# Attention stacks in fp32r of 48 rows, even heads on partitions 0-63 and odd heads on 64-127

## The edit

The digits become two of fp32r (hi, lo), and a head's stack has three products, 48 rows, with the same two rows for the maximum behind them. Even heads lie on partitions 0 to 49, odd heads on 64 to 113, in the same columns. The four units of a slot are issued two at a time, one of each half (`r`), in the order maxima of half 1, scores of half 0, maxima of half 0, scores of half 1. The step for the middle digit is gone from ScalarE, VectorE and GpSimd. Each stack is still written by six DMAs, each of 64 partitions of float32 instead of 128 of bf16; a quarter's maxima are written by four DMAs instead of two. The values of two slots are multiplied in two runs of two chunks instead of one of four.

```diff
-KPARTS = ("hi", "hi", "mid", "hi", "lo", "mid")
-QPARTS = ("hi", "mid", "hi", "lo", "hi", "mid")
-PART = {"hi": 0, "mid": 1, "lo": 2}
+KPARTS = ("hi", "hi", "lo")
+QPARTS = ("hi", "lo", "hi")
+PART = {"hi": 0, "lo": 1}
 STACK = len(KPARTS) * HD
 MROWS = 2
+
+
+SIDES, SIDE = 2, P // 2
+assert STACK + MROWS <= SIDE
 
 
 PAIRS = H // 2
 SLOTS = B * 2 * PAIRS
 LAG = 6
-VALUES_AT = {1: (0, 1, 2, 3)}
 PR_RING = 3
 UNITS = 4
+VALUES_AT = {2: (0, 1), 4: (2, 3)}
...
-ROWS, POOL_ROWS = range(len(KPARTS)), {0: (0, 2, 4), 1: (3, 5)}
+ROWS, POOL_ROWS = range(len(KPARTS) * SIDES), {0: (1, 3, 5), 1: (4, 5)}
...
-    return UNITS * (2 * PAIRS * b + PAIRS * j + PAIRS + LAG + 1) + 1
+    return UNITS * (2 * PAIRS * b + PAIRS * j + PAIRS + LAG) + FFN_LATER
...
-        parts = sb("parts", [P, 2, 3, S], BF16)
-        qs = sb("qs", [STACK + MROWS, B, H, S], BF16)
-        ks = sb("ks", [STACK + MROWS, B, H, S], BF16)
-        one = sb("one", [MROWS, S], BF16)
+        parts = sb("parts", [P, 2, 2, S], F32R)
+        qs = sb("qs", [P, B, PAIRS, S], F32R)
+        ks = sb("ks", [P, B, PAIRS, S], F32R)
         mx = sb("mx", [P, 2, 2, HC])
-        mneg = sb("mneg", [HC, 2, MROWS, HALF], BF16)
+        mneg = sb("mneg", [HC, 2, MROWS, HALF], F32R)
...
-            for part, ready, n in (("hi", part_st, 1), ("mid", part_st, 2), ("lo", left_st, 2)):
-                for t in rows:
+            for part, ready in (("hi", part_st), ("lo", left_st)):
+                for n in rows:
+                    t, r = divmod(n, SIDES)
                     if kind[t] == part:
-                        eng.wait_ge(ready[m], n)
-                        eng.dma_start(dst[HD * t:HD * (t + 1), b, HC * c:HC * (c + 1), tokens(m)],
-                                      parts[:, buf, PART[part], cols]).then_inc(done[m], 16)
+                        eng.wait_ge(ready[m], 1)
+                        eng.dma_start(dst[SIDE * r + HD * t:SIDE * r + HD * (t + 1), b, GROUP * c:GROUP * (c + 1),
+                                          tokens(m)].bitcast(F32), parts[r::SIDES, buf, PART[part], cols].bitcast(F32)
+                                      ).then_inc(done[m], 16)
...
-                for k in range(MROWS):
-                    sp.dma_start(qs[STACK + k:STACK + k + 1, b, HC * c:HC * (c + 1),
-                                    HALF * j:HALF * (j + 1)], mneg[:, q % 2, k, :]
-                                 ).then_inc(mrow_in[q], 16)
+                for r in range(SIDES):
+                    for k in range(MROWS):
+                        row = SIDE * r + STACK + k
+                        sp.dma_start(qs[row:row + 1, b, GROUP * c:GROUP * (c + 1), HALF * j:HALF * (j + 1)].bitcast(F32),
+                                     mneg[GROUP * r:GROUP * (r + 1), q % 2, k, :].bitcast(F32)).then_inc(mrow_in[q], 16)
...
-                nc.gpsimd.tensor_tensor(z, r, part[:, 0, :], ALU.subtract).then_inc(left_st[m], 1)
-                pool.wait_ge(part_st[m], 2)
-                nc.gpsimd.tensor_tensor(part[:, 2, :], z, part[:, 1, :], ALU.subtract).then_inc(left_st[m], 1)
+                nc.gpsimd.tensor_tensor(part[:, LO, :], r, part[:, HI, :].bitcast(F32),
+                                        ALU.subtract).then_inc(left_st[m], 1)
...
             def exp(i, k):
 
-                act.wait_ge(s_mm, UNITS * i + k + 1)
                 if i >= PR_RING:
                     act.wait_ge(pv_mm, (i - PR_RING) // 2 + 1)
-                nc.scalar.activation(pr[:, i % PR_RING, k % 2, 2 * (k // 2):2 * (k // 2) + 2, :],
-                                     ps_s[:, k % 2, :, :], ACT.Exp,
-                                     scale=float(HD) ** -0.5).then_inc(exp_st, 1)
+                for r in range(SIDES):
+                    act.wait_ge(s_mm, UNITS * i + SIDES * k + r + 1)
+                    nc.scalar.activation(pr[:, i % PR_RING, r, 2 * k:2 * k + 2, :], ps_s[:, r, :, :], ACT.Exp,
+                                         scale=float(HD) ** -0.5).then_inc(exp_st, 1)
 
             def store_o(g):
                 b, j, own = g // 8, g // 4 % 2, g % 4
...
-            def middle_part(m):
-                act.wait_ge(left_st[m], 1)
-                buf, cols = place(m)
-                copy(parts[:, buf, 1, cols], rem[:, buf, cols]).then_inc(part_st[m], 1)
...
-                nc.vector.tensor_tensor(rem[:, buf, cols], rope[:, buf, cols], parts[:, buf, 0, cols],
+                nc.vector.tensor_tensor(parts[:, buf, LO, cols], rope[:, buf, cols],
+                                        parts[:, buf, HI, cols].bitcast(F32),
                                         ALU.subtract).then_inc(left_st[m], 1)
 
-            def low_part(m):
-                dve.wait_ge(part_st[m], 2)
-                buf, cols = place(m)
-                nc.vector.tensor_tensor(parts[:, buf, 2, cols], rem[:, buf, cols], parts[:, buf, 1, cols],
-                                        ALU.subtract).then_inc(left_st[m], 1)
-
             def maximum(i, k):
 
                 b, j, p = slot(i)
-                dve.wait_ge(m_mm, UNITS * i + k + 1)
-                h = 2 * p + k // 2
-                nc.vector.tensor_reduce(mx[:, h // HC, k % 2, h % HC:h % HC + 1], ps_m[:, k % 2, :],
-                                        AX_X, ALU.max).then_inc(mx_st, 1)
...
-            def scores(i, k):
+            def scores(i, k, r):
 
                 b, j, p = slot(i)
-                h = 2 * p + k % 2
-                if i == 0 and k == 0:
-                    pe.wait_ge(one_in, 16)
-                if p % GROUP == 0 and k == 0:
-                    pe.wait_ge(mrow_in[4 * b + 2 * j + p // GROUP], 16 * MROWS)
-                e = UNITS * i + k
-                if e >= 2:
-                    pe.wait_ge(exp_st, e - 1)
-                rows = slice(0, STACK + MROWS)
+                rows = slice(SIDE * r, SIDE * r + STACK + MROWS)
+                if (i, k, r) == (0, 0, 0):
+                    pe.wait_ge(one_in, 16 * SIDES)
+                if p % GROUP == 0 and (k, r) == (0, 0):
+                    pe.wait_ge(mrow_in[4 * b + 2 * j + p // GROUP], 16 * SIDES * MROWS)
+                e = UNITS * i + SIDES * k + r
+                if e >= SIDES:
+                    pe.wait_ge(exp_st, e - SIDES + 1)
                 for c in range(2):
-                    ins = mm(ps_s[:, k % 2, c, :], ks[rows, b, h, tok(2 * (k // 2) + c)],
-                             qs[rows, b, h, HALF * j:HALF * (j + 1)], c == 0, c == 1)
+                    ins = mm(ps_s[:, r, c, :], ks[rows, b, p, tok(2 * k + c)],
+                             qs[rows, b, p, HALF * j:HALF * (j + 1)], c == 0, c == 1)
                 ins.then_inc(s_mm, 1)
 
-            def max_scores(i, k):
+            def max_scores(i, k, r):
 
                 b, j, p = slot(i)
-                h = 2 * p + k // 2
-                if p % GROUP == 0 and k == 0:
+                rows = slice(SIDE * r, SIDE * r + STACK)
+                if p % GROUP == 0 and (k, r) == (0, SIDES - 1):
                     for m in NEEDS.get((b, j, p // GROUP), ()):
                         stacked(pe, m)
-                e = UNITS * i + k
-                if e >= 2:
-                    pe.wait_ge(mx_st, e - 1)
-                rows = slice(0, STACK)
-                mm(ps_m[:, k % 2, :], qs[rows, b, h, tok(2 * j + k % 2)], ks[rows, b, h, :]).then_inc(m_mm, 1)
+                e = UNITS * i + SIDES * k + SIDES - 1 - r
+                if e >= SIDES:
+                    pe.wait_ge(mx_st, e - SIDES + 1)
+                mm(ps_m[:, r, :], qs[rows, b, p, tok(2 * j + k)], ks[rows, b, p, :]).then_inc(m_mm, 1)
...
-                i, k = u // UNITS, u % UNITS
-                if 0 <= i - LAG < SLOTS:
-                    scores(i - LAG, k)
-                if 0 <= i < SLOTS:
-                    max_scores(i, k)
+                i, k = u // UNITS, u % UNITS // SIDES
+                for r in range(SIDES if u % SIDES == 0 else 0):
+                    if 0 <= i < SLOTS:
+                        max_scores(i, k, SIDES - 1 - r)
+                    if 0 <= i - LAG < SLOTS:
+                        scores(i - LAG, k, r)
                 for g in range(SLOTS // 2):
-                    for c in VALUES_AT.get(u - UNITS * (2 * g + 1 + LAG + 1), ()):
+                    for c in VALUES_AT.get(u - UNITS * (2 * g + 1 + LAG), ()):
                         values(g, c)
```

More of the change, by code:

```diff
@@ L107 @@
 STACK_AT = (22, 33, 39, 50, 58, 67)
-QK_READ, ROTATE, HIGH, MIDDLE = PIECES["qk"], PIECES["qk"] + 2, PIECES["qk"] + 7, PIECES["qk"] + 9
+QK_READ, ROTATE, HIGH = PIECES["qk"], PIECES["qk"] + 2, PIECES["qk"] + 7
 LAST = (B - 1, 1)
+FFN_LATER = 5
 PROLOGUE_WARM = (9, 29)
 def ffn_at(b, j):
-    return UNITS * (2 * PAIRS * b + PAIRS * j + PAIRS + LAG + 1) + 1
+    return UNITS * (2 * PAIRS * b + PAIRS * j + PAIRS + LAG) + FFN_LATER
 def maxima_at(q):
@@ L281, in build @@
         one_in = sem("one_in")
-        one_st = sem("one_st")
         idn_in = sem("idn_in")
@@ L412, in max_rows @@
                 was_emptied(sp, ("maxima", q))
```

(46 more changed lines are left out.)

## What the kernel has to compute

```python
# x: (16, 512, 256); H = 16, HD = 16
q, k, v = (heads(x @ w.T) for w in (w_q, w_k, w_v))
q, k = rope(q), rope(k)
att = softmax(einsum('bqhd,bkhd->bhqk', q, k) / sqrt(HD))
x = layernorm(x + einsum('bhqk,bkhd->bqhd', att, v).reshape(b, s, H * HD) @ w_o.T)
base = x @ W_base + b_base
h = relu(einsum('btd,ndh->nbth', x, W_enc) + b_enc)           # 8 experts
recon = einsum('nbth,nhd->nbtd', h, W_dec) + b_dec
top1 = argmin(mean((recon - x) ** 2, axis=(2, 3)), axis=0)    # one expert per sequence
mid = relu(x @ W_down[top1] + b_down[top1])
x = layernorm(x + base + mid @ W_up[top1] + b_up[top1])
```

## The kernel as it stood

| | |
|---|---|
| time, median of 3 runs | 229.56 us (229.32 to 229.72) |
| profiled execution, slowest core's span | 227.3 us (cores 223.6 to 227.3) |
| TensorE busy | 199.4 us, 88% |
| TensorE weight loads busy | 135.3 us, 60% |
| VectorE busy | 144.4 us, 64% |
| ScalarE busy | 121.9 us, 54% |
| GpSimd busy | 62.4 us, 27% |
| share of the chain that ended last | TensorE 63%, VectorE 14%, DMA 8%, ScalarE 5%, issue 4% |
| mean granted TensorE clock, slowest core | 0.944 |

### Profiler output for the unedited kernel

The page is one execution under the profiler, slowest core; times in us unless marked ns, Lnnn a source line. Parts: engine busy times, 40 slices in busy tenths (PEclk is TensorE's granted clock), DMA queues, the critical chain, the costliest instruction groups (busy, mean ns, idle before and its releaser), DMA issues.

```text
span 227.3 us, 4251 instructions; the slowest of 8 cores (223.6 to 227.3 us)
## 1 busy us (share of the span) xinstructions
PE 199.4 (88%) x1573; PEld 135.3 (60%) x1574; DVE 144.4 (64%) x327; ACT 121.9 (54%) x261; POOL 62.4 (27%) x76
## 2 busy tenths in 40 slices
PE   7896595599999799899999999999998989999990
PEld 2552491476754344564467856459666755999870
DVE  3696368346776966888873598885495440258345
ACT  2246135324888887785554647567564688203110
POOL 2147417707366865550100000100000110012003
PEclk9999678576999999999699999999999999999998
DMA  6949968120018959749600000000000001000102
GB/s 103 277 116 125 240 133 131 13 71 1 1 44 130 221 89 116 82 73 150 107 1 3 0 2 4 0 4 0 1 3 1 3 0 49 0 0 4 46 0 92
DMA packets 16088, 13.86 MB, mean 61 GB/s; under 512 B 3666, under 2 KB 14867, under 8 KB 16003
## 3 DMA queue, kind: packets, MB, share of 16 engines
q1 hardware_dynamic: 15588, 12.09, 30.3%
q0 software_dynamic: 480, 1.51, 3.0%
HBM read 6.12 MB, written 1.05 MB: 32 GB/s over the span
## 4 chain that ended last, share of the span: by engine, by line
PE 63%; DVE 14%; DMA 8%; ACT 5%; issue 4%; SPq 2%; POOL 1%; DVEq 0%; ACTq 0%
PE work L1058 25%; PE ps_o L1058 13%; PE ps_s L1058 11%; PE ps_m L1058 11%; DVE mx L798 5%; DMA ks<-parts 5%; ACT pr L569 3%; DMA trig<-sinT 3%; PE work L1176 1%; DVE x L875 1%; ACT parts L562 1%; DVE xraw L926 1%; POOL rstd L523 1%; SPq L377 1%; DVE bn L860 1%
## 5 line engine op out<-in xcount | busy, mean ns | idle before, releaser
L798 DVE TENSOR_REDUCE mx<-ps_m 128x1 f32<-128x512 f32 x128 | 85.7, 687 | 44.4 <-PE ps_m L1058 43.1
L569 ACT ACTIVATE pr<-ps_s 128x512 f32<-128x512 f32 x128 | 74.7, 599 | 43.0 <-PE ps_s L1058 41.9
L1058 PE MATMUL ps_m<-ks,qs 96*128 96x512 bf16 x128 | 52.5, 411 | 12.3 <-DMA ks<-parts 9.2
L1058 PE MATMUL ps_s<-qs,ks 98*128 98x256 bf16 x256 | 50.7, 282 | 3.7 <-ACT pr L569 3.3
L523 POOL TENSOR_TENSOR rstd<-ve,mhalf 128x1 f32<-128x1 f32 x16 | 8.5, 550 | 113.6 <-DVE ve L870 113.6
L1058 PEld LDWEIGHTS ps_s<-qs,ks 98*128 98x128 bf16 x256 | 18.2, 100 | 24.2 <-ACT pr L569 11.7
L1058 PE MATMUL ps_o<-pr,vs 128*17 128x256 f32 x512 | 30.7, 380 | 0.0
L1058 PE MATMUL work<-xt,wqkv 128*128 128x512 f32 (+1 forms) x60 | 26.3, 503 | 2.0 <-ACT xt L562 1.4
L1058 PEld LDWEIGHTS ps_m<-ks,qs 96*128 96x128 bf16 x128 | 13.2, 103 | 20.7 <-issue 9.9
L1058 PEld LDWEIGHTS ps_o<-pr,vs 128*17 128x17 f32 x512 | 13.4, 97 | 14.3 <-issue 4.8
L1058 PE MATMUL work<-x1T,wenc 128*128 128x256 f32 x96 | 17.3, 307 | 0.0
(11 more groups left out here) (134 smaller groups left out, 250.7 us busy)
## 6 DMA issues: line engine op xcount, KB each, us to landing
ks<-parts SPq DMA_DIRECT2D x22, 128.0 KB, 4.9
qs<-parts SPq DMA_DIRECT2D x12, 128.0 KB, 5.0
qs<-parts SPq DMA_DIRECT2D x21, 64.0 KB, 2.7
xraw<-xT SPq DMA_DIRECT2D x4, 256.0 KB, 5.0
x<-x SPq DMA_DIRECT2D x1, 1024.0 KB, 7.6
out<-x SPq DMA_DIRECT2D x4, 256.0 KB, 2.2
turning<-wup SPq DMA_DIRECT2D x1, 520.0 KB
x<-encT POOLq DMA_DIRECT2D x1, 512.0 KB, 7.7
```

Of the source, the lines that this page charges most:

```text
L569: nc.scalar.activation(pr[:, i % PR_RING, k % 2, 2 * (k // 2):2 * (k // 2) + 2, :], ps_s[:, k % 2, :, :], ACT.Exp, scale=float(HD) ** -0.5 ...
L798: nc.vector.tensor_reduce(mx[:, h // HC, k % 2, h % HC:h % HC + 1], ps_m[:, k % 2, :], AX_X, ALU.max).then_inc(mx_st, 1)
L1058: return nc.tensor.matmul(dst, lhsT, rhs, start=first, stop=last, skip_group_check=True)
```

## On the chip

Slower: a run takes 8.5% more time than it did.

The changed kernel takes 250.81 us (248.24 to 252.20) against 229.54 us before, a ratio of 1.085 with an interval of 1.079 to 1.091. Its profiled execution took 248.24 us; the slowest core spans 246.4 us. Two of its four runs (251.82 and 252.20 us) were slow ones, so the ratio compares the mean of the other two, 249.0 us, with 229.5 us: a loss of 19.5 us, where the medians of all runs differ by 21.3.

What follows compares the result with a forecast made beforehand. TensorE was taken to bound the kernel between 60 and 195 us. From 229.6 us, 14 us came off for the array and 2 us ahead of the loop, giving 213.6; the prediction was 213.5 us, range 205 to 223.

Steps and rivals of the forecast that it cites:

- milder case: In the loop: VectorE becomes the limit and TensorE's clock falls in the waits, stopping the gain near 222 us.
- smaller bursts of values: In the loop: values in smaller bursts should leave fewer gaps for the two readers; no size given.
- The gain on the array: Scores and maxima in the loop: opposite halves stream together, saving 0.3 us per two units, from a range of 0.10 to 0.44.
- 52 groups: Two-unit groups in slots with both scores and maxima, forecast to gain 16 us; 24 groups of one kind perhaps 3 more.
- share for VectorE: In the loop: VectorE can't follow below about 83% of today's time, so 14 of the 19 us were counted.
- The slower case that was priced: In the loop: halves don't overlap, a fifth of 0.78 us of loads is bare; adds 8 us, near 236; slower 0.12.
- The stretch ahead of the loop: Before the loop: dropping the middle digit takes copies and a subtraction off the paths to both stacks, 2 us together.

## Afterwards

### Why the forecast of a gain was wrong

**The main cause, and the step that failed.** The forecast took 14 us off for the array and put nothing into its sum for TensorE's clock; a falling clock was only to stop the gain, near 222 us. In fact the changed kernel, 8.5% or 19.5 us slower, was granted the lower clock, 1.2 GHz, for 59 instead of 23 us of the span on die 0, which is worth up to 18 us. The stacks of 48 and 50 rows bring this. With only the order of the change, on stacks of 96 rows, TensorE was busy for 36.1 of 40 us between 100 and 140 us and had a clock of 0.96; in the changed kernel, busy for 36.0 us, it had 0.79. And with 48 rows instead of 96 in the maxima matmuls of the kernel before, in bf16 and in the old order, the time went from 228.7 to 273.1 us and the clock from 0.95 to 0.84; 48 rows in the scores as well gave 296.8 us and 0.78.

How the rows act is not shown. One such matmul between taller ones leaves about 0.10 us bare on either side, which the busy time does not show, and these gaps alone are worth up to 26 of the 44 us of that run. The other part is the clock, and whether it answers to the rows or to the gaps is open. Nor is low the rule with 48 rows: one core of that run had 0.52 from 60 to 100 us and 1.00 from 160 to 180 us.

The Trainium skill, "TensorE: Matmul & The Clock Gate", Part 1, says that the gate follows how busy the engine has been. By that rule alone an engine that is busy for 40 of 40 us would have been granted its full clock. On the core with 0.52 it was not, as long as busy is read as the busy time of the profile.

**Waits for VectorE have a share.** The prediction had them as its milder case. In the changed kernel the clock falls where TensorE has just been partly idle, as at 120 us (busy for 2.49 of 4 us) and at 156 us (2.20 of 4 us). With VectorE's maxima over half the keys, which takes 33 us of work off it, the kernel took 244.5 us at the median (238.6 at the lowest) instead of 250.8. But idle time alone does not do it. That kernel was idle for under 10 us between 60 and 200 us and the clock of a core still fell 3 to 8 times, where with 96-row stacks in the new order it was idle for 11 us and fell once or twice. The price of this case, 222 us, was far off.

**The second cause is the order.** Issuing maxima and scores of two units together and the values in two runs, with bf16 and 96 rows kept, took 235.7 us against 228.8, 3.1% more, with die medians of the clock of 0.949 and 0.943. The waits of the maxima's weight loads for VectorE rose from 8.6 to 14.4 us. The prediction expected smaller bursts of values to leave fewer gaps, which is refuted for the order as a whole; the values were not moved by themselves.

**The gain on the array, forecast at 0.3 us for two units.** The mechanism was right: matmuls on opposite halves start 0.01 us apart, and a group of two units that took 0.98 us with 96 rows takes 0.68. The prediction left out the change of height, 0.10 us bare ahead of the group and as much behind it, which 96-row groups have only ahead of values. What is left is 0.20 us where values follow and 0.04 us where fp32r products follow. If both are equally frequent, that is some 6 us over 52 groups instead of 16 (an estimate). Some 2 us of it went into more idle time, 12 to 14 us between 60 and 200 us, where the 96-row stacks in the same order had 11. The prediction's share for VectorE, 14 of 19 us, was not worked out: 16.03 of 20 us is 80%, and 83% only against TensorE's 19.16. The Trainium skill, "TensorE: Matmul & The Clock Gate", Part 3, says that a weight load overlaps matmuls in flight only if they are on other row groups. That fits the bare 0.10 us of the half-height group behind a matmul on all rows, but not the 96-row loads, which stood behind such matmuls without a gap.

**The slower case that was priced.** The prediction put 236 us on halves that don't overlap and loads that stand bare. The halves did overlap. When they were kept from it, with all rows on one half, the kernel took 302.3 us, at a clock of 0.76, so this price was far too low as well.

**The stretch ahead of the loop, forecast at 2 us.** The first maxima matmul came 1.1 us earlier and that of the second stack 1.5 us, on the slowest cores of each run. This step held, somewhat oversized.

**How the parts add.** Order +7 us, clock up to +18 us, array -6 us, idle time +2 us and the stretch ahead of the loop -1 us make up to 20 us, against 19.5 measured. This sum is an estimate, since the clock's part is a bound and the order was measured with the other stacks. The parts also interact: the same 48-row stacks in the former order, one unit at a time, took 282.0 us at 0.79. So within these stacks the paired order and the overlap are what saves the kernel from worse. Not separated: whether fp32r adds to the loss of clock (the runs on the kernel before show that it isn't needed for it), and why a 128-row matmul ahead of each maxima, which took 297.8 us, left the clock at 0.64 from 60 to 100 us and let it be 1.00 from 100 to 140 us on one core.

### What to carry to other kernels

Before splitting a contraction of 96 rows into two of 48 that run side by side, ask what the shorter matmuls do to TensorE's clock, and count the full clock of the profile before as part of what is at stake: here the rows of each matmul were halved and the kernel lost 8.5%. A cheap probe is to shorten the contraction in the old kernel and to time only that. When an overlap is forecast, look also at both ends of the group, because much of what is won inside it (0.30 us) can be lost where the height changes (0.10 us on each side).

### What the runs showed of the hardware

- The busy time of the profile does not settle the granted clock: 96 and 98 rows gave 0.95, 48 rows in the maxima 0.84, 48 rows in scores and maxima 0.78, at the same count of instructions and columns. With the order kept, and 36 of 40 us busy in both, 96-row stacks had 0.96 and the 48-row ones 0.79.
- Two matmuls of 48 and 50 rows on opposite halves run together (starts 0.01 us apart), and the kernel with them has a clock of 0.88, where the same matmuls on one half had 0.76.
- A 48-row matmul ahead of or behind one of 98 or 128 rows leaves about 0.10 us of the array bare, in fp32r and in bf16, and it counts as busy; 96-row matmuls behind those of 128 rows left none.
- An fp32r weight load of 48 rows takes as long as one of 128: 210 ns here for the maxima, 188 ns for the decoder weights, while bf16 loads of 96 rows took 103 ns. The Trainium skill, "TensorE: Matmul & The Clock Gate", section "LDWEIGHTS (loading the stationary operand)", puts the time down to the columns and not to the rows; the trace agrees. Half the rows therefore save nothing on loads, and fp32r doubled them.
